# Attention and FFN kernel on eight cores: keys issued behind x, contexts issued once own rows have landed

**Profiler page.** How to read it: one execution, slowest core, us unless ns; L and a number is a source line. 1 busy time by engine, 2 the same in 40 slices (tenths; PEclk the granted TensorE clock), 3 DMA queues, 4 the chain that set the end, 5 groups by cost and what they waited for, 6 DMA issues and landing times.

```text
span 275.4 us, 10141 instructions; the slowest of 8 cores (267.4 to 275.4 us)
## 1 busy us (share of the span) xinstructions
PE 216.4 (79%) x3955; PEld 144.1 (52%) x3970; DVE 216.1 (78%) x542; ACT 169.2 (61%) x400; POOL 190.0 (69%) x170
## 2 busy tenths in 40 slices
PE   0279255599859899799788999998899999976483
PEld 0255033257536667476556677565565766743131
DVE  2659588665867899968985989798989999999932
ACT  1594674547754978758875887755764755743340
POOL 1896089788557758665786497689779779769400
PEclk9999869689997999979997999999999999999959
DMA  6989988974574486985496575645476454412024
GB/s 147 313 250 366 267 293 225 244 254 148 149 224 131 103 277 199 318 221 164 146 302 192 162 240 195 197 164 149 154 245 193 130 185 126 157 79 76 0 80 159
DMA packets 19179, 52.48 MB, mean 191 GB/s; under 512 B 3832, under 2 KB 6008, under 8 KB 19128
## 3 DMA queue, kind: packets, MB, share of 16 engines
q1 hardware_dynamic: 18608, 51.50, 60.0%
q10 hardware_dynamic: 520, 0.28, 0.4%
HBM read 41.72 MB, written 10.06 MB: 188 GB/s over the span
## 4 chain that ended last, share of the span: by engine, by line
PE 50%; DVE 18%; issue 12%; ACT 11%; DMA 5%; SPq 1%; POOL 1%; DVEq 0%; ACTq 0%; POOLq 0%
PE work L703 10%; PE y L751 6%; PE qk L669 6%; PE turn L602 4%; PE turn L587 4%; DMA x_sb<-in_x 3%; ACT zq L1005 2%; PE arg L649 2%; PE y L749 2%; PE work L682 2%; PE work L716 2%; DVE bn L1195 2%; DMA arg_queries<-query_parts 2%; PE y L730 2%; DVE o_sb L1319 2%
## 5 line engine op out<-in xcount | busy, mean ns | idle before, releaser
L396 POOL TENSOR_TENSOR x<-x,h_r 128x512 f32<-128x512 f32 x30 | 32.4, 1079 | 21.2 <-DVE x L1269 16.3
L403 POOL TENSOR_TENSOR x<-x,w_out 128x512 f32<-128x512 f32 x30 | 41.8, 1394 | 2.5 <-POOL x L396 0.5
L703 PE MATMUL work<-c_first,dec 128*64 128x65 f32 x512 | 37.0, 226 | 5.3 <-DVE dec L1219 3.6
L703 PEld LDWEIGHTS work<-c_first,dec 128*64 128x64 f32 x512 | 33.1, 140 | 14.2 <-issue 10.3
L858 ACT ACTIVATE dec<-arg 128x384 f32<-128x384 f32 x64 | 30.5, 477 | 12.1 <-PE arg L652 12.0
L703 PE MATMUL work<-c_sb,dec 128*64 128x65 f32 x512 | 37.2, 227 | 0.0
L408 POOL TENSOR_TENSOR x<-x,o_sb 128x512 f32<-128x512 f32 x29 | 36.8, 1285 | 0.0
L669 PE MATMUL qk<-qT,kT 64*64 64x128 f32 (+1 forms) x1024 | 31.1, 259 | 7.1 <-issue 3.8
L669 PEld LDWEIGHTS qk<-qT,kT 64*64 64x64 f32 x1024 | 26.2, 139 | 13.9 <-issue 11.2
L1219 DVE TENSOR_TENSOR dec<-qk,dec 128x768 f32<-128x768 f32 x32 | 30.3, 946 | 3.8 <-PE qk L669 3.7
L703 PEld LDWEIGHTS work<-c_sb,dec 128*64 128x64 f32 x512 | 33.1, 140 | 0.2 <-issue 0.2
(11 more groups left out here) (168 smaller groups left out, 550.8 us busy)
## 6 DMA issues: line engine op xcount, KB each, us to landing
c_sb<-in_ctx SPq DMA_DIRECT2D x16, 520.0 KB, 5.8
x_sb<-in_x SPq DMA_DIRECT2D x16, 512.0 KB, 7.0
kT<-in_keys SPq DMA_DIRECT2D x16, 512.0 KB, 9.4
o_sb<-in_x SPq DMA_DIRECT2D x16, 512.0 KB, 4.2
out<-o_sb SPq DMA_DIRECT2D x15, 512.0 KB, 3.5
c_first<-in_ctx SPq DMA_DIRECT2D x32, 130.0 KB, 4.2
arg_queries<-query_parts SPq DMA_DIRECT2D x15, 144.0 KB
query_parts<-arg_queries SPq DMA_DIRECT2D x2, 576.0 KB
```

Of the source, the lines that this page charges most:

```text
L396: eng.tensor_tensor(h, h, h_r[:, t * NH:(t + 1) * NH].unsqueeze(2).broadcast_to([P, NH, DH]), ALU.mult).then_inc(h_normed[t].sem, 1)
L403: eng.tensor_tensor(h, h, w_out[:, :], ALU.mult).then_inc(h_scaled[t].sem, 1)
L703: last = mm(work_ps[rows, u, c * W:(c + 1) * W], heads_dec[:, slot * Q:(slot + 1) * Q], src, start=True, stop=True)
```

**Timings so far.**

| what | value |
|---|---|
| median of 3 runs | 277.19 us (275.21 to 280.74) |
| the profiled execution: its time / span of its slowest core | 277.1 / 275.4 us |
| TensorE, VectorE, ScalarE, GpSimd busy | 79%, 78%, 61%, 69% of the span |
| chain that ended last | PE 50%, DVE 18%, issue 12%, ACT 11%, DMA 5%, SP 1% |
| of it DMA x_sb / DMA arg_queries | 3% / 2% |
| median issue to landing: x, keys, own rows | 7.0, 9.4, 4.2 us |
| median issue to landing: context, first context rows | 5.8, 4.2 us |
| moved in the slices from 103.3 and 110.2 us on | 199 and 318 GB/s |

**Reference program.**

```python
x = x + attention(layernorm(x), ctx, ctx)    # 8 heads of 64
x = x + ffn(layernorm(x))                    # fp8 e4m3 GEMM 512x512, bf16 bias
# attention, per head (S = 256):
gi = concat([q, k, v]); ig = gi @ igate_w.T + igate_b; fg = gi @ fgate_w.T + fgate_b
cs = cumsum(log_sigmoid(fg))
log_D = where(tril, cs[:, None] - cs[None, :], -inf) + ig[None, :]
D = exp(log_D - max(log_D))
C = (q @ k.T) / sqrt(64) * D
h = (C / (max(|sum C|, exp(-max log_D)) + 1e-6)) @ v
out = layernorm(h) * out_w                   # per head
```

**Modification.**

`load_keys` moves from behind `load_own` to right behind `load_x`. A new wait, `own_landed`, stands between `load_own` and `load_first`: SP issues the first context rows, and with them the context and the stores behind it, when the own rows just issued have landed.

```diff
+            def own_landed(b):
+                if live(b):
+                    sp.wait_ge(own_in[b.k % OWN_RING], b.count(16, 16, OWN_RING))
+
             def slot(m):
                 if live(m + 10):
                     load_x(m + 10)
+                if live(m + 7):
+                    load_keys(m + 7)
                 if live(m + 1 - PART_RING) and live(m + 1):
                     load_parts(sp, m + 1)
                 if live(m - 1):
                     load_own(m - 1)
-                if live(m + 7):
-                    load_keys(m + 7)
+                own_landed(m - 1)
                 if live(m) and live(m + 1) and m.k > 0:
                     load_first(m + 1)
                 if live(m) and live(m + 3):
```

**Forecast.** The prediction took TensorE to pace the kernel behind the prologue (busy 79% of the span, 50% of the chain of waits). It summed 277.2 + 2.1 + 0.5 = 279.8 us, with a range of 275.8 to 283.6.

**Outcome.** Slower: a run takes 3.2% more time than it did.

The changed kernel takes 284.79 us (median of 4 runs, 283.63 to 286.79) against 276.20 us of the kernel before (4 runs, 273.97 to 280.74): 1.032 times as long, 95% interval 1.026 to 1.038. It is slower by 8.6 us. The forecast was 279.8 us, slower but by a third of that, and the measured time lies above the range's upper end of 283.6. Ratios with an interval leave out executions that ran longer at a lower granted clock of one die, or over 1.5% above the fastest of their kernel, while medians keep them, so the two can differ a little.

What follows compares the result with a forecast made beforehand.

Steps and rivals of the forecast that it cites:

- Keys ahead of the parts delay TensorE: SP's issue order: keys ahead of the decay parts add 2.1 us (0.43 + 1.65), plus 0.5 us guessed for a second place.
- The new wait ahead of the contexts costs nothing: SP's wait for own rows delays first context rows and context about 4.2 us, within about 5.2 us free: put at nothing.
- The parts are the one load that counts, as only TensorE's waits do: Behind the prologue, the decay parts are the one SP-placed transfer TensorE waits for; 5.88 us from issue on the chain.
- The rival, transfers sharing the engines so that held-back contexts make room for the parts: DMA engines: holding back 0.78 MB of context frees the parts of as much traffic as keys add; time stays 276.5 us.

**Why the prediction was wrong in its size.**

The main cause: two loads, x (awaited by VectorE's statistics) and the decay parts (awaited by TensorE), are used as soon as they land, and the change makes SP issue other transfers shortly ahead of both. Behind the prologue a core waits on average 5.7 us for the two in the changed kernel and 0.2 us in the kernel before, and the time rose by 8.6 us, from 276.20 to 284.79. With contexts as late as ever but x and the parts ahead of them, the waits are 1.1 us and the median is 279.89 against 276.33; with the parts alone ahead of them it is 293.65 against 278.35, and x is what is awaited. A smaller way stands beside it: the new wait at times holds SP past the moment when the result to store is ready, and the next loads are then issued late. Some 1.7 of the 5.7 us fall behind a store issued over 1 us late.

In the traces of the two kernels the delay of a batch's result, mean of the eight cores, grows from 1.5 us at the first batch to 7.7 at the sixth, about when the last keys have been loaded (issued at 161.87 us on the slowest core), and is 6.6 to 7.3 us at all later ones, though the wait for own rows stays.

- **Keys ahead of the parts delay TensorE: right, and about the right size.** The prediction took 2.1 us for one place, from the keys' 0.52 MB at 318 GB/s and 0.43 us of issue, and 0.5 us, a guess, for a second. With the keys moved alone the kernel took 281.62 us against 277.56, ratio 1.013 (1.003 to 1.023); 2.6 us would be 1.009, inside the interval. With both edits the parts took 8.35 us to land in the slot that the prediction had read, 5.88 before.
- **The new wait ahead of the contexts costs nothing: this step failed.** With the wait alone the kernel took 280.77 us against 277.56, ratio 1.012 (1.003 to 1.020), and together with the keys the two cost 3.2%. The prediction held the 4.2 us of delay against the 5.2 us for which SP stood idle ahead of the store, and saw that nobody uses a context within a batch. Indeed no core waits for contexts in the changed kernel. But the idle time was also the time in which the contexts landed, ahead of the next slot's parts. In the slot read, their last issue ended 6.0 us ahead of the store before and 1.5 us after, and the context itself, 0.53 MB, landed 1.4 us ahead of the parts' issue before and 1.3 us behind it after. Nor was the idle time always enough: SP issued 18 of 93 stores over 1 us after the result, where it had been none of 98.
- **The parts are the one load that counts, as only TensorE's waits do: this step failed too.** The list of idle time ahead of VectorE had x with 6.7 us in five waits over the whole span, and the prediction does not speak of it. Behind the prologue it is 0.4 us, in one wait, on the slowest core of the kernel before: that x arrived as it was needed, without slack. With the wait alone the mean over the cores is 2.9 us.
- **The rival, transfers sharing the engines so that held-back contexts make room for the parts, did not come.** The prediction had the time stay at 276.5 us by it, 0.7 us under its own 277.2 without a term for the difference. Held back, the contexts came close ahead of the parts. With them directly ahead of x, keys and parts, the parts wait was 11.7 us and the kernel took 296.11 us against 277.56.
- **A loop from the store over own rows and contexts to the next store**, the first theory behind the result, was cut at its first link by a fourth buffer: SP's wait for the store ahead of own rows went from 31.7 to 0.7 us, stores issued over 1 us late from 18 to 6, and the ratio stayed at 1.032.

The Trainium skill, in "DMA: Bandwidth & Descriptors", section "Queues, rings and completion order", says that each DMA engine takes a queue's descriptors in ring order, and that a transfer's completion increment lands only after all earlier writes of that engine. The runs agree in that a small load issued behind bulk counts as landed late (8.35 us for the parts' 0.14 MB). Whichever of the two loads is moved ahead of the bulk stops being awaited, or nearly (parts 11.7 to 0.0 us, then x 11.0 to 0.9), but this is not the queue alone: with the parts and contexts ahead of it SP issued x 4.5 us after the store, and 0.4 us after it with x at the head.

What stays open: whether the last order, with x and parts ahead of late contexts, is as fast as the kernel before, or up to a per cent slower. Its four runs, 275.65 to 283.59 us, don't tell; the mean span of its cores, 270.3 to 273.2 us against 269.8 to 271.9, makes a large remainder unlikely. How much of the delay is the queue and how much is SP's program was not separated by a run, in the changed kernel or in the orders with the parts first; the 1.7 of 5.7 us above is a reading of the traces.

**What to carry to other kernels.**

A wait that delays a transfer nobody is waiting for is not free: ask which urgent load is issued next in the same queue, and how much of the delayed bulk will still be under way then. List the loads that have no slack by their waits in the stretch itself, not over the whole span, and issue those ahead of all else; an issuer's idle time ahead of them may be the time in which the queue empties.

**What was not expected of the hardware.**

A wait of TensorE can cost more than its length. On the slowest core of the changed kernel it stood idle 1.86 us for the parts, until 116.90 us (start us, us, idle in brackets):

```profile
113.61 0.81 PE L756 MATMUL y<-w_ffn,zq 128*128 128x512 bf16 x3
...
116.90 0.30 PE L654 MATMUL arg<-arg_queries,arg_keys 112*64 112x256 bf16 x1 [1.86 <-DMA arg_queries<-query_parts]
...
118.15 1.91 PE L756 MATMUL y<-w_ffn,zq 128*128 128x512 bf16 x4
```

From 117.5 to 121.0 us its granted clock was 0.52 of full, the lower of its two levels (1.2 GHz, against 2.4) for nearly all of that stretch, and four FFN matmuls took 1.91 us together, where three had taken 0.81 us ahead of the wait. On four of the eight cores the clock fell so within 1.3 us behind a wait of 1.7 to 3.6 us for the parts, and on none in the kernel before. It falls behind other idle time too: on core 0 before, from 118.3 us, behind 1.84 us of idle time that ended at 117.1. From 85 to 240 us the mean granted clock of the eight cores was 0.99 before, 0.98 after, and 0.99 with x and the parts ahead of the contexts, where the waits are nearly gone. How much of the 8.6 us this makes was not separated.
